# Inverse row sums of an attention step, spread over the lines of each head by way of DRAM in place of TensorE

## The chip, the cores and the metric

One core of one Trainium2 chip runs the whole kernel. The time is device microseconds of one execution. The engines are TensorE (PE; its weight loads are listed as PEld), VectorE (DVE), ScalarE (ACT), GpSimd (POOL) and the DMA queue of SyncE (SP).

## The reference

One transformer block of 8 sequences (batches here) of 512 tokens, width 256: a modulated layer norm, latent attention with 16 heads, a gated residual, a second modulated layer norm, a mixture of 16 experts (top 4, 128 seats each) with a shared expert, and a gated residual. The part that matters here is the softmax and the sum over values:

```
scores = einsum("bqhd,bkhd->bhqk", q_full, k_full) * scale
scores = where(causal, scores, -1e30)
probs  = softmax(scores, axis=-1)
attn   = einsum("bhqk,bkhd->bqhd", probs, v)
```

## The kernel before, in words

Attention is done in the latent space of 64 columns. A step treats one pair of heads of one batch: 8 steps a batch, 64 in all. p is the place of the pair in its batch (0 to 7) and g counts all steps. Tokens are in 4 tiles of 128. With the causal mask a head has four units of scores, one for each tile of queries, 512, 384, 256 and 128 keys wide; UNITS lists the eight units of a pair, widest first.

Within a step every engine runs a written order, and semaphores hold the orders together:

- PE: the projection of the rotary part of the pair after next (`q_rotary`), scores of units 3 and 4 (`scores`, L774 to L776, three products each), the projection of its latent part (`q_latent`), scores of units 5 to 7, the value products of the step before (`values`, L816), then the turning of this step's probabilities in six groups (`turn_probs`, L795; GROUPS names each group's units and bank of PSUM), then `spread_sums` (L805), then the scores of units 0 to 2 of the next step. Scores of unit 0 go into bank 0, which held group 3, and wait until DVE has copied that out; unit 1 goes into bank 1, which held group 4, and waits for ACT's copy.
- DVE: maxima of the scores (`maxima`, L1408), the rotary products of a later query, `invert_sums` (L1414), `values_out` (L1431), the copies of groups 3 and 5 (`group_out`, L1422), the low part of a query (`q_low`, L1401), maxima of the next step's first three units.
- ACT: exponentials with their row sums (`exps`, L1153), the high parts of later queries, the copies of groups 0, 1, 2 and 4 (L1162), then `sums_out` (L1170).
- POOL: for each step the sum of a rotary query (L569), `widen` (L562) and its low part (L573), and between them the scatter of the routing entries, roots and shared sums.
- SP: `move_query` carries the query of the pair after next from its staging buffer to where the scores read it, in two moves of 64 lines as soon as the latent part is ready and four of 32 lines as soon as the rotary part is (L445). Between steps it also loads and stores rows of the batch; `gate_rows` (L467) copies the gates of a batch from DRAM to DRAM. SP does all this in one order, and a wait there holds everything behind it.

The row sums become a divisor in this way. The probabilities are left unscaled; DVE inverts the eight columns of sums (`prec`, 128 x 8). POOL widens them to 128 x 512 (`wide`), each column over the 64 columns of a head. PE turns `wide` by four transposes into a bank of PSUM, where line h*64+d, column q then holds the inverse sum of query q of head h. ACT copies the bank into `rb` (which shares its memory with `th`), and DVE multiplies the values by `rb` in `values_out`, one step later (in the profile `rb` stands as `th`, and `wide` as `mid`).

After step 7 of a batch comes `middle`: products of the next batch's rows (L974), the value products and `values_out` of step 7, the output products (L945), norms and router. In the last batch the products of a next batch are missing.

Of the kernel before, what the change touches and what calls it, by code (L numbers as in the profile page):

```python
# [23 lines left out]
P = 128  # L24
B, S, H = 8, 512, 256
T = B * S
NT = S // P
# [16 lines left out]
UO = [sum(UW[:u]) for u in range(NU)]  # L44
SBANK = [0, 1, 2, 0, 1, 2, 0, 1]
# [36 lines left out]
def adaln_block(nc, x, wkva, wqnT, wqpe, wkT, wvT, wo, qgam, kgam, sgate, sup, sdown,  # L82
# [3 lines left out]
    mod_dram = nc.dram_tensor("mod_dram", (B, 4 * H), F32, kind="Internal").ap()  # L86
    h2_dram = nc.dram_tensor("h2_dram", (T + P, 2 * H), F32, kind="Internal").ap()
# [15 lines left out]
    with ExitStack() as ctx:  # L103
# [82 lines left out]
        wide = mid  # L186
        rb = th
        midT = sb("midT", [P, 3, S])
        lgT = sb("lgT", [NE, S])
        lmax = sb("lmax", [P, NT])  # L190
# [122 lines left out]
        wide_ready = sem("wide_ready")  # L313
        r_ps = sem("r_ps")
        rb_ready = sem("rb_ready")
# [83 lines left out]
        def _(sp):  # L399
# [47 lines left out]
            def move_query(b, p, fresh=False):  # L447
# [26 lines left out]

            def batch(b, n, more):
# [3 lines left out]
                move_query(n, 2)  # L479
                if more:  # L480
                    load_x(n + 1)
                move_query(n, 3)
                store_batch(b)
                move_query(n, 4)
                load_modb(n)
                move_query(n, 5)
                gate_rows(n)
                for p in range(6, NPAIR):
                    move_query(n, p)

            for p in range(NPAIR):
                move_query(0, p, p < 2)
                if p == 2:
                    load_x(1)
# [14 lines left out]
        def _(pool):  # L509
# [56 lines left out]
            def query_rotary(g, slot, w=None):  # L566
# [3 lines left out]
                if w is not None:  # L570
                    widen(w)
# [64 lines left out]
            def between(b, n, more):  # L636
# [8 lines left out]
                query_rotary(n * NPAIR + 2, 0, n * NPAIR)  # L645
                for p in range(1, NPAIR - 2):
                    query_rotary(n * NPAIR + p + 2, p % 2, n * NPAIR + p)
# [5 lines left out]
                widen(n * NPAIR + NPAIR - 2)  # L653
                widen(n * NPAIR + NPAIR - 1)
# [1185 lines left out]
```

## Time and profile before

| | us |
|---|---|
| median of 3 runs | 1194.12 (1193.44 to 1194.33) |
| the profiled execution | 1192.75 |
| its span, first to last instruction | 1190.9 |
| PE busy | 1108.2 (93%) |
| DVE busy | 780.3 (66%) |
| ACT busy | 628.1 (53%) |
| POOL busy | 477.9 (40%) |
| share of the chain that ended last: PE, DVE, ACT, POOL, DMA | 62%, 16%, 5%, 5%, 3% |

Busy time counts an engine's instructions, overlapping ones once. A matmul's end is modelled, so PE's busy share overstates how full it is; the loads of its weights (PEld) show better when it went on. In a timeline row the first number is the start in us from the first instruction of the span, the second how long the row lasts, then engine, line, operation, output<-inputs, shape, count, and in brackets how long the engine had been idle and what released it. Rows of a kind that follow one another are merged.

### The profile page before, as it was taken

What the parts mean: (1) busy time and instruction counts of PE and PEld (TensorE: products, weight loads), DVE (VectorE), ACT (ScalarE), POOL (GpSimd) and SP (SyncE); (2) the same over time, 40 slices, a digit from 0 to 9 for tenths busy, and PEclk for the clock granted to TensorE, in tenths of its full rate; (3) what the DMA queues carried; (4) which work ended last, traced back from release to release, by engine and by line L of the source; (5) the groups of instructions that cost most, each with busy time, mean ns of one, the idle gap of its engine ahead of it and who ended that gap; (6) DMA issues with size and microseconds to landing.
All of it is one profiled execution on the core that took longest, in us unless ns stands there. A gap on an engine that the chain in (4) does not pass through costs nothing.

```text
span 1190.9 us, 20543 instructions
## 1 busy us (share of the span) xinstructions
PE 1108.2 (93%) x6444; PEld 862.2 (72%) x6444; DVE 780.3 (66%) x2404; ACT 628.1 (53%) x1840; POOL 477.9 (40%) x524
## 2 busy tenths in 40 slices
PE   6699999999999999999999999999999999998792
PEld 3488777877688767877687768887688768885471
DVE  3567658774787568775777568775777378764541
ACT  2367635765377535764377625763476626762120
POOL 1223114651455324650455234641555234532364
PEclk8899999999999999999999999999999999999896
DMA  9353404450345104540345114530354114530893
GB/s 303 119 123 77 85 1 121 128 125 1 89 107 142 37 18 124 131 100 1 88 116 133 36 34 109 146 85 1 89 139 115 33 40 107 133 78 19 252 227 37
DMA packets 87551, 114.62 MB, mean 96 GB/s; under 512 B 16346, under 2 KB 51096, under 8 KB 87456
## 3 DMA queue, kind: packets, MB, share of 16 engines
q1 hardware_dynamic: 68416, 98.56, 32.8%
q0 software_dynamic: 7168, 6.20, 2.7%
q10 hardware_dynamic: 11872, 8.65, 2.6%
q8 instruction: 53, 0.87, 0.3%
q14 instruction: 42, 0.34, 0.1%
HBM read 35.56 MB, written 15.11 MB: 43 GB/s over the span
## 4 chain that ended last, share of the span: by engine, by line
PE 62%; DVE 16%; ACT 5%; issue 5%; POOL 5%; DMA 3%; SPq 2%; ACTq 1%; POOLq 0%; DVEq 0%
PE PS L816 11%; PE PS L795 9%; PE PS L776 5%; PE PS L775 5%; PE PS L774 5%; PE PS L974 3%; DVE probs L1408 3%; PE PS L945 3%; PE PS L805 2%; PE PS L924 2%; PE PS L926 2%; PE PS L744 2%; PE PS L746 2%; PE PS L745 2%; PE PS L748 2%
## 5 line engine op out<-in xcount | busy, mean ns | idle before, releaser
L1153 ACT ACTIVATE probs<-probs,nmax 128x512 f32<-128x512 f32 (+3 forms) x512 | 283.3, 554 | 170.7 <-DVE nmax L1408 167.8
L1408 DVE CUSTOM_DVE_ANT_0 probs<-PS,cmask 128x512 f32<-128x512 f32 (+3 forms) x512 | 229.3, 487 | 90.8 <-PE PS L776 90.6
L774 PE MATMUL PS<-kTh,qT 128*128 128x512 f32 (+3 forms) x512 | 177.0, 346 | 5.2 <-DMA qT<-qstage 5.2
L1162 ACT ACTIVATE pT<-PS 128x384 f32<-128x384 f32 (+3 forms) x320 | 125.3, 454 | 80.6 <-PE PS L795 80.6
L776 PE MATMUL PS<-kTh,qT 128*128 128x512 f32 (+3 forms) x512 | 165.8, 324 | 0.0
L775 PE MATMUL PS<-kTl,qT 128*128 128x512 f32 (+3 forms) x512 | 165.3, 323 | 0.0
L569 POOL TENSOR_TENSOR qr<-qr 128x512 f32<-128x512 f32 x64 | 81.5, 1274 | 206.5 <-DVE qr L1394 206.3
L795 PE MATMUL PS<-ident,probs 128*128 128x128 f32 x1280 | 158.4, 275 | 5.7 <-DVE nmax L1408 3.3
L795 PEld LDWEIGHTS PS<-ident,probs 128*128 128x128 f32 x1280 | 139.6, 140 | 19.8 <-issue 14.4
L816 PE MATMUL PS<-pT,kmat 128*64 128x512 f32 (+3 forms) x1024 | 152.0, 439 | 0.3 <-issue 0.3
L631 POOL DMA_INDIRECT tab_dram<-entry,slot x112 | 111.6, 996 | 33.1 <-issue 27.3
L945 PE MATMUL PS<-wvo,oT 128*128 128x256 f32 x512 | 121.1, 382 | 3.3 <-ACT hT L1215 3.3
L816 PEld LDWEIGHTS PS<-pT,kmat 128*64 128x64 f32 x1024 | 68.0, 136 | 76.0 <-issue 62.4
L1422 DVE COPY pT<-PS 128x512 f32<-128x512 f32 (+2 forms) x192 | 81.3, 464 | 63.2 <-PE PS L795 63.2
L573 POOL TENSOR_TENSOR qstage<-qr,qstage 128x512 fp32r<-128x512 f32 x64 | 82.5, 1289 | 75.9 <-ACT qstage L1148 75.9
L774 PEld LDWEIGHTS PS<-kTh,qT 128*128 128x128 f32 x512 | 97.0, 189 | 17.4 <-issue 7.2
L945 PEld LDWEIGHTS PS<-wvo,oT 128*128 128x128 f32 x512 | 93.0, 190 | 19.5 <-ACT hT L1215 6.3
L775 PEld LDWEIGHTS PS<-kTl,qT 128*128 128x128 f32 x512 | 97.0, 190 | 8.6 <-issue 1.7
L776 PEld LDWEIGHTS PS<-kTh,qT 128*128 128x128 f32 x512 | 97.0, 189 | 5.4
L1153 ACT ACTIVATION_READ_ACCUMULATOR probs<-probs,nmax 128x1 f32 x512 | 95.5, 186 | 0.0
L1394 DVE TENSOR_TENSOR qr<-PS,sinT_sb 64x512 f32<-64x512 f32 x128 | 88.1, 688 | 2.6
L1431 DVE TENSOR_TENSOR oT<-PS,th 128x512 f32<-128x512 f32 x64 | 44.0, 688 | 59.9 <-PE PS L816 59.9
(254 smaller groups left out, 1808.7 us busy)
## 6 DMA issues: line engine op xcount, KB each, us to landing
qT<-qstage SPq DMA_DIRECT2D x128, 256.0 KB
qT<-qstage SPq DMA_DIRECT2D x256, 128.0 KB
x_in<-in_x SPq DMA_DIRECT2D x8, 512.0 KB, 4.0
modb<-mod_dram SPq DMA_DIRECT2D x8, 512.0 KB, 4.6
h_dram<-mod_dram SPq DMA_DIRECT2D x8, 512.0 KB, 9.3
h_dram<-h SPq DMA_DIRECT2D x8, 512.0 KB, 3.3
out<-base SPq DMA_DIRECT2D x8, 512.0 KB, 3.5
pT<-in_wo SPq DMA_DIRECT2D x1, 2048.0 KB, 10.9
```

The lines of the kernel that those rows point to most:

```text
L573: pool.tensor_tensor(qstage[slot][:, 3, :], qr[:, 0, :], qstage[slot][:, 2, :].bitcast(F32), ALU.subtract).then_inc(pel_ready, 1)
L631: pool.indirect_dma_start(tab_dram[:, :], bass.IndirectOffsetOnAxis(ap=slot[:, j:j + 1], axis=0), entry[:, j, :], None, bounds_check=NE * ...
L774: pe.matmul(PS[:, bank, 0:n], qh, kTh[:, 0:n], start=True, stop=False)
L775: pe.matmul(PS[:, bank, 0:n], qh, kTl[:, 0:n], start=False, stop=False)
L776: pe.matmul(PS[:, bank, 0:n], ql, kTh[:, 0:n], start=False, stop=True).then_inc(s_ps, 1)
L795: mm = pe.transpose(PS[:, bank, col:col + P], probs[:, UO[u] + j * P:UO[u] + (j + 1) * P], ident[:])
L816: mm = pe.matmul(PS[h * KL:(h + 1) * KL, OBANK, j * P:S], kmat[:, j, 0:KL], pT[:, h, j, j * P:S], start=j == 0, stop=j == NT - 1)
L945: mm = pe.matmul(PS[:, bank, 0:H], oT[:, p, bass.ts(t, P)], wvo[:, p, :], start=p == 0, stop=p == NPAIR - 1)
L1153: act.activation(probs[:, UO[u]:UO[u] + UW[u]], probs[:, UO[u]:UO[u] + UW[u]], ACT.Exp, scale=-1.0, bias=nmax[:, u:u + 1], accum_out=psums ...
L1162: cp = act.activation(pT[:, h, 0:i + 1, bass.ts(i, P)], PS[:, bank, col:col + UW[u]].rearrange("p (j q) -> p j q", q=P), ACT.Copy)
L1394: return dve.tensor_tensor(qr[to:to + KL, 1, :], PS[frm:frm + KL, PEBANK, :], sinT_sb[frm:frm + KL, :], ALU.mult)
L1408: dve.tensor_tensor_reduce(out=probs[:, UO[u]:UO[u] + UW[u]], in0=PS[:, SBANK[u], 0:UW[u]], in1=cmask[:, S - UW[u]:S], scale=-1.0, scalar= ...
```

## The change: the diff

POOL's `widen`, PE's four transposes and ACT's copy of 128 x 512 are gone. PE now turns the eight columns themselves by one transpose (`turn_sums`), which waits for DVE's reciprocal instead of POOL; ACT copies the result, 8 lines of 128, into SBUF (`precT`, in the memory of `lgT`, two places by turns). SP writes it to a scratch tensor in DRAM, waits for the write, and reads it back twice, once for each head, each read spreading 512 numbers over 64 lines of `rb`. `values_out` waits for both reads. The sums are written by ACT in the order head, tile (UC) so that a head's rows lie together. On SP the write comes ahead of the moves of the query after next, the two reads between its first two moves and its last four. The loads and stores of rows keep their places between the steps.

```diff
+UC = [h * NT + i for h, i in UNITS]
+    sums_dram = nc.dram_tensor("sums_dram", (2, NU, P), F32, kind="Internal").ap()
-        wide = mid
+        precT = lgT[0:NU, 0:2 * P].rearrange("u (k q) -> u k q", k=2)
...
+            def sums_kept(b, p):
+                wait_alone(sp, precT_ready, b * NPAIR + p + 1)
+                sp.dma_start(sums_dram[p % 2], precT[:, p % 2, :]).then_inc(sums_out, 16)
+            def sums_spread(b, p):
+                g = b * NPAIR + p
+                wait_alone(sp, sums_out, 16 * (g + 1))
+                wait_alone(sp, oT_ready, g + 1)
+                for h in range(2):
+                    sp.dma_start(rb[h * KL:(h + 1) * KL, :],
+                                 sums_dram[p % 2, h * NT:(h + 1) * NT, :].rearrange("t q -> (t q)").partition_broadcast(KL)
+                                 ).then_inc(rb_landed, 16)
...
+            def move_query(b, p, fresh=False, sums=None):
...
                 for h in range(2):
                     move(p, 0, 0, h, h * KL, KL)
+                if sums is not None:
+                    sums_spread(b, sums)
                 wait_alone(sp, pel_ready, g + 1)
...
+            def step(b, p):
+                sums_kept(b, p)
+                if p < NPAIR - 2:
+                    move_query(b, p + 2, sums=p)
+                else:
+                    sums_spread(b, p)
...
-            def widen(g):
-                wait_alone(pool, inv_ready, g + 1)
-                pool.tensor_copy(wide[:].rearrange("p (t h d) -> p h t d", t=NT, h=2),
-                                 prec[:].rearrange("p (h t) -> p h t", h=2).unsqueeze(3).to_broadcast(
-                                     [P, 2, NT, KL])).then_inc(wide_ready, 1)
...
-            def spread_sums(g):
-                pe.wait_ge(wide_ready, g + 1)
+            def turn_sums(g):
+                pe.wait_ge(inv_ready, g + 1)
                 pe.wait_ge(pT_act, 4 * g + 2)
-                for t in range(NT):
-                    mm = pe.transpose(PS[:, RBANK, bass.ts(t, P)], wide[:, bass.ts(NT - 1 - t, P)], ident[:])
-                mm.then_inc(r_ps, 1)
+                pe.transpose(PS[0:NU, RBANK, 0:P], prec[:], ident[:]).then_inc(r_ps, 1)
...
-                                   bias=nmax[:, u:u + 1], accum_out=psums[:, u:u + 1]).then_inc(exp_ready, 1)
+                                   bias=nmax[:, u:u + 1], accum_out=psums[:, UC[u]:UC[u] + 1]).then_inc(exp_ready, 1)
...
-            def sums_out(g):
+            def sums_turned(p, g):
                 act.wait_ge(r_ps, g + 1)
-                act.wait_ge(oT_ready, g + 1)
-                act.activation(rb[:], PS[:, RBANK, :], ACT.Copy).then_inc(rb_ready, 1)
+                act.activation(precT[:, p % 2, :], PS[0:NU, RBANK, 0:P], ACT.Copy).then_inc(precT_ready, 1)
...
-                dve.wait_ge(rb_ready, g + 1)
+                dve.wait_ge(rb_landed, 32 * (g + 1))
```

## Rows read from the trace of the kernel before

**Rows 1.** The page, section 1: busy time, share of the span, instructions.

```profile
PE 1108.2 (93%) x6444; PEld 862.2 (72%) x6444; DVE 780.3 (66%) x2404; ACT 628.1 (53%) x1840; POOL 477.9 (40%) x524
```

**Rows 2.** Timeline of a plain step, the fourth of its batch: its end, and `values_out`.

```profile
499.27 1.08 DVE L1422 COPY pT<-PS 128x512 f32<-128x512 f32 x2 [0.98 <-PE PS L795]
...
499.61 0.47 PEld L805 LDWEIGHTS PS<-ident,mid 128*128 128x128 f32 x4
...
499.98 0.51 ACT L1162 ACTIVATE pT<-PS 128x384 f32<-128x384 f32 x1
500.07 0.19 PEld L774 LDWEIGHTS PS<-kTh,qT 128*128 128x128 f32 x1
...
508.75 0.69 DVE L1431 TENSOR_TENSOR oT<-PS,th 128x512 f32<-128x512 f32 x1 [0.19 <-PE PS L816]
510.42 0.69 DVE L1422 COPY pT<-PS 128x512 f32<-128x512 f32 x1 [0.98 <-PE PS L795]
```

**Rows 3.** Timeline at the end of the seventh step of a batch.

```profile
534.58 1.21 DVE L1422 COPY pT<-PS 128x512 f32<-128x512 f32 x3
534.89 0.42 PEld L805 LDWEIGHTS PS<-ident,mid 128*128 128x128 f32 x4
...
535.38 0.19 PEld L774 LDWEIGHTS PS<-kTh,qT 128*128 128x128 f32 x1
```

**Rows 4.** Groups by line and shape: count, busy us, mean ns, idle before.

```profile
L1170 ACT ACTIVATE th<-PS 128x512 f32<-128x512 f32 x64 | 39.9, 623 | 3.0 <-PE PS L805 3.0
...
L562 POOL COPY mid<-prec 128x512 f32<-128x512 f32 x64 | 39.0, 609 | 109.1 <-DVE prec L1414 109.1
...
L1162 ACT ACTIVATE pT<-PS 128x128 f32<-128x128 f32 x64 | 18.8, 294 | 0.0
```

**Rows 5.** Waits: who waited for whom, us in total, times, longest.

```profile
PEld PS L805 <- POOL mid L562: 4.4, 9, 1.4
```

**Rows 6.** Timeline at the end of the first step of a batch.

```profile
598.70 0.53 ACT L1162 ACTIVATE pT<-PS 128x384 f32<-128x384 f32 x1
...
599.27 0.19 PEld L774 LDWEIGHTS PS<-kTh,qT 128*128 128x128 f32 x1
```

**Rows 7.** Timeline at the end of the kernel's very first step.

```profile
71.10 0.47 ACT L1162 ACTIVATE pT<-PS 128x384 f32<-128x384 f32 x1
...
72.11 0.19 PEld L774 LDWEIGHTS PS<-kTh,qT 128*128 128x128 f32 x1
```

**Rows 8.** Timeline of an eighth step's end and the products after it.

```profile
548.11 0.49 ACT L1162 ACTIVATE pT<-PS 128x384 f32<-128x384 f32 x1 [0.21 <-PE PS L795]
548.13 0.47 PEld L805 LDWEIGHTS PS<-ident,mid 128*128 128x128 f32 x4
...
548.57 0.57 PEld L974 LDWEIGHTS PS<-wkva_sb,hT 128*128 128x128 f32 x3
...
555.50 0.69 DVE L1431 TENSOR_TENSOR oT<-PS,th 128x512 f32<-128x512 f32 x1 [6.44 <-PE PS L816]
```

**Rows 9.** Timeline of the last batch's eighth step.

```profile
1073.77 1.27 DVE L1422 COPY pT<-PS 128x512 f32<-128x512 f32 x3 [2.28 <-PE PS L795]
1074.10 0.49 ACT L1162 ACTIVATE pT<-PS 128x384 f32<-128x384 f32 x1 [0.21 <-PE PS L795]
...
1077.56 0.69 DVE L1431 TENSOR_TENSOR oT<-PS,th 128x512 f32<-128x512 f32 x1 [2.51 <-PE PS L816]
```

**Rows 10.** The tile `tab`, loaded once (16 KB) late in the kernel.

```profile
DMA to landing us min/median/max: 1.6/1.6/1.6
```

**Rows 11.** The tile `modb`, 512 KB from DRAM over 128 lines, eight times.

```profile
DMA to landing us min/median/max: 3.5/4.6/5.1
```

**Rows 12.** The page, section 6: DMA issues, KB each, us to landing.

```profile
h_dram<-mod_dram SPq DMA_DIRECT2D x8, 512.0 KB, 9.3
```

**Rows 13.** Timeline of SP's queue, the moves of two steps.

```profile
501.39 5.30 SPq L445 DMA_DIRECT2D qT<-qstage  x6
...
512.56 4.87 SPq L445 DMA_DIRECT2D qT<-qstage  x6
```

More of the change, by code:

```diff
@@ L312, in adaln_block @@
         inv_ready = sem("inv_ready")
-        wide_ready = sem("wide_ready")
         r_ps = sem("r_ps")
-        rb_ready = sem("rb_ready")
+        precT_ready = sem("precT_ready")
+        sums_out = sem("sums_out")
+        rb_landed = sem("rb_landed")
         pT_ps = sem("pT_ps")
@@ L478, in batch @@
                 store_rows(b)
-                move_query(n, 2)
+                step(n, 0)
                 if more:
                     load_x(n + 1)
-                move_query(n, 3)
+                step(n, 1)
                 store_batch(b)
-                move_query(n, 4)
+                step(n, 2)
                 load_modb(n)
-                move_query(n, 5)
+                step(n, 3)
                 gate_rows(n)
-                for p in range(6, NPAIR):
-                    move_query(n, p)
+                for p in range(4, NPAIR):
+                    step(n, p)
+            for p in range(2):
+                move_query(0, p, True)
             for p in range(NPAIR):
-                move_query(0, p, p < 2)
-                if p == 2:
+                step(0, p)
+                if p == 0:
                     load_x(1)
@@ L558, in roots_post, with query_rotary @@
                 root(rstd2[:, 3:], mv2[:, 3:, 1], LN_EPS, eps2, rs2_ready, 2 * b + 1)
-            def widen(g):
-                wait_alone(pool, inv_ready, g + 1)
-                pool.tensor_copy(wide[:].rearrange("p (t h d) -> p h t d", t=NT, h=2),
-                                 prec[:].rearrange("p (h t) -> p h t", h=2).unsqueeze(3).to_broadcast(
-                                     [P, 2, NT, KL])).then_inc(wide_ready, 1)
-            def query_rotary(g, slot, w=None):
+            def query_rotary(g, slot):
                 wait_alone(pool, turned_ready, g + 1)
                 pool.tensor_tensor(qr[:, 0, :], qr[:, 0, :], qr[:, 1, :], ALU.add).then_inc(rope_ready, 1)
-                if w is not None:
-                    widen(w)
                 wait_alone(pool, peh_ready, g + 1)
@@ L644, in between @@
                 counts(b, False)
-                query_rotary(n * NPAIR + 2, 0, n * NPAIR)
+                query_rotary(n * NPAIR + 2, 0)
                 for p in range(1, NPAIR - 2):
-                    query_rotary(n * NPAIR + p + 2, p % 2, n * NPAIR + p)
+                    query_rotary(n * NPAIR + p + 2, p % 2)
                     if p == 1:
@@ L788, in turn_probs @@
                     if k == 1 and not first:
-                        pe.wait_ge(rb_ready, g)
+                        pe.wait_ge(precT_ready, g)
                     if k == 5:
@@ L864, in step @@
                 turn_probs(g, first, (4, 5))
-                spread_sums(g)
+                turn_sums(g)
                 if not last:
@@ L1189, in step @@
                 group_out(g, 4)
-                sums_out(g)
+                sums_turned(p, g)
                 if p < NPAIR - 1:
```

7 lines of the change are left out of this document (1 added, 6 removed).

## The prediction

> **What bounds the kernel now.** I read the page first, then the timeline of single steps, then waits and DMA. The page has TensorE (PE) busy for 93% of the span [rows 1], so the obvious reading is that PE work taken away is time gained. The timeline says otherwise for the place where this change takes it away.
>
> A step (one pair of heads, 64 in all) ends on PE with the turning of the probabilities (L795), then the spreading of the inverse sums (L805, four transposes), then the first scores of the next pair (L774). Those first scores go into bank 0, which DVE must first have emptied by its copy of group 3 (L1422). In a plain step that copy begins at 499.27 and, at 0.69 us for 512 columns, ends at 499.96; the scores' first weight load starts at 500.07, 0.11 later [rows 2]. PE's loads of the four transposes end at 500.08, so both conditions are met together and the trace alone does not say which rules. The seventh step of a batch decides it: there the transposes' loads end at 535.31, PE stands idle, and the scores' load starts at 535.38, again 0.11 after the end of the copy (534.58 plus 0.69) [rows 3]. So 0.11 is what it takes from DVE's last element to PE's load, and in plain steps the copy already rules. The four transposes lie in the copy's shadow. Taking three away leaves PE idle there and moves nothing.
>
> **The change part by part.**
>
> *Three transposes fewer.* Four loads take 0.47 us with 0.14 for the last, so 0.11 apart [rows 2]; three are 0.33. In the plain steps, and in the seventh of a batch, this is worth 0 by the argument above. Bounds: 0, and 0.33 in each of 56 steps that go on with scores. I take 0.
>
> *The wait for POOL's widening copy (L562, 609 ns [rows 4]) becomes a wait for DVE's reciprocal.* PE's loads waited for that copy nine times, 4.4 us in all, 1.4 at most [rows 5]. Is this time gained? Most of the nine are in the first step of a batch, but there the second score's load at 599.27 starts 0.04 after ACT's copy of group 4, which empties bank 1, ends (598.70 plus 0.53) [rows 6]. An earlier first score leaves the second where it is: 0. In the very first step ACT's copy of group 4 ends at 71.57 and the second score's load starts at 72.11 [rows 7], so with 0.05 for the handover 0.5 us is to be had, once. The rest of the 4.4 us I leave in the range.
>
> *The eighth step of a batch.* Here no score follows but the products L974, whose first bank has long been free: their load starts at 548.57, just as the transposes' loads end [rows 8]. The 0.33 us is real here, 7 times, 2.3 us, if the inverse sums then arrive in time for what follows (below). The last batch has no such products; its value products need the copies of the probabilities, and those end later than the transposes: ACT's at 1074.59, DVE's at 1075.04 [rows 9]: 0.
>
> *ACT and POOL.* ACT's copy of the sums falls from 0.62 us (128x512) to about 0.29, the row of 128x128 [rows 4]. ACT then waits for DVE's maxima in either case: 0. POOL's 0.61 goes from the time in which it waits for ACT's high part of the rotary query: 0. POOL gains no work.
>
> *The new way: ACT's copy, write to DRAM, two reads of 128 KB, product on DVE (L1431).* Call A the end of ACT's small copy and L the time from A to the landing of both reads. SP issues the write, in most steps two query moves that it would issue here anyway, waits for the write, and issues the reads; the other four moves queue behind this wait. No row is like the write. Nearest: a 16 KB load on a quiet queue lands after 1.6 us [rows 10], a 512 KB load spread over partitions after 3.5 at least, 4.6 at the median and 5.1 at most [rows 11]. With 0.4 for the second read's issue, L on a quiet queue lies between 1.6 + 0.4 + 1.6 = 3.6 and, with the large load's median for the reads and its least for the write, 3.5 + 0.4 + 4.6 = 8.5. I take 2.0 for the write (nearer to the 1.6), 0.45 for the second issue, 2.3 for 128 KB (between 1.6 and 3.5, nearer the smaller), 0.25 for the handovers: L = 5.0.
>
> The fixed part of such a chain is what the Trainium skill warns of. "DMA: Bandwidth & Descriptors" (Anatomy of one DMA, fitted there on GpSimd's path) gives about 2.0 us for each DMA apart from its data, most of it the receipt of the last byte, heaviest where that goes to DRAM; by it the chain costs 4.0 plus issue and data, an estimate of 5.3 with 256 KB at its rate and 0.45 for the issue, and the last batch below would lose 0.3 more. The 1.6 us of the 16 KB load is under that figure.
>
> - Plain step: A = 499.98 + 0.51 + 0.29 = 500.78; DVE's product starts at 508.75 and could end as late as 510.42, when group 3 begins, without delaying anything [rows 2]. So L may be 8.0 for no wait and 8.95 for no harm. The reads queue behind two query moves: six moves, two of 64 lines x 1024 floats and four of half that, are issued over 5.30 us from 501.39 [rows 13], about the pace at which they drain, so the first two, half of the bytes, hold the engines for some 2.7 us, from about 502.7 if bytes start to move 1.3 us after the issue (an estimate from the 1.6 of the 16 KB load). The reads, half as much again, come after them and are in at about 506.8, A + 6. Hidden, with 2 us to spare. The last moves, issued by 506.7 now and landed some 1.6 later, come 1.5 us later still, near 509.8; the next first score needs them one step on, at 500.07 plus 11.17 (the moves' issue recurs at 512.56). Hidden as well.
> - Eighth step: A = 548.11 + 0.49 + 0.29 = 548.89; the product starts at 555.50, and 0.33 earlier when PE is ahead [rows 8]. L may be 6.3. With 5.0 it holds and the 2.3 us stand; at 8.5 each of the 7 costs 1.9 us against now.
> - Last batch: A = 1074.10 + 0.49 + 0.29 = 1074.88, and the product starts at 1077.56 [rows 9]. Nothing lies between but the value products, so this is exposed: 5.0 - 2.7 = 2.3 us lost, from 0.9 to 5.8, all on the path, as PE's output product waits for it.
> - The gate rows' copy (DRAM to DRAM, 9.3 us [rows 12]) goes out once in each of 7 batches after the fourth step's moves, and the fifth step's write and reads queue into it. I expect L near 8 there, inside the 8.95: 0, and up to 1 us in each of the 7.
>
> *Sum:* -0.5 - 2.3 + 2.3 = -0.5 on the profiled execution's 1192.75 us (span 1190.9 and 1.85 around it), so 1192.25; that execution lies 1.37 under the median of 1194.12. Like against like, the median becomes 1193.6.
>
> **The rivals.**
>
> 1. *Late reads (slower).* The write's landing in DRAM is the unknown. Point of decision: L above 6.3 in the eighth step. At L = 7 the last batch loses 4.3 and the eighth steps 7 x (0.7 - 0.33) = 2.6 in place of their gain: -0.5 + 4.3 + 2.6 = +6.4, 1200.5. At 8.5 it is +18, 1212. For it: two landings in series where one engine copy stood, and no row for the write. Against: the quiet queue's 1.6.
> 2. *Late in every step (much slower).* If SP's wait for the write holds its queue so long that L passes 8.95 in plain steps, or the last four moves land more than about 1.3 us later than I work out, DVE or PE stalls in some 48 steps: half a microsecond in each is +24, 1218. For it: SP is already busy with moves for 5.3 us of each step. Against: the 2 us to spare.
> 3. *PE is the bound (faster).* If the 0.11 us is no handover but chance, each of 56 + 7 steps gains 0.33: 63 x 0.33 = 20.8, less 2.3 and with the 0.5: -19, 1175. For it: 93% busy. Against: the same 0.11 where PE demonstrably waits.
> 4. *Quick reads (slightly faster).* L = 3.6: the last batch loses 0.9 only, and 1 us more of POOL's 4.4 comes back: -2.9, 1191.2. For it: the queue is quiet in the last batch.
> 5. *It does not do what it says:* DVE, not PE, might take the load; but DVE's instructions are the same in number and shape, so I give it nothing.
>
> **How the numbers follow.** A change below 0.2% (2.4 us) can't be told from none here. Forecast, 1193.6 with its own range 1191.7 to 1196.5: 0.48. Rival 1: 0.21. Rival 2: 0.06. Rival 3: 0.07. Rival 4: 0.15, of which two thirds are beyond the 2.4 us. The gate rows alone costing 3 to 6 us: 0.03. Faster: 0.07 + 0.10 and 0.02 from the forecast's own edge, 0.19. Slower: 0.21 + 0.06 + 0.03, 0.30. Same: 0.51. The range leaves out rival 3 and most of rival 2 and of rival 1's upper end: 1189 to 1204.
>
> **What would show it.** After: PE's loads before the first score end about 0.33 earlier and PE is idle until 0.11 after the group 3 copy; plain steps still 11.15 to 11.2 us apart; L974 starts 0.33 us earlier after the eighth step's group 5; DVE's product waits for PE, not for a DMA, everywhere but in the last batch, where it waits some 2 us for the reads. Wrong would be: plain steps shorter than 11.1 us (rival 3), DVE's product released by a DMA in eighth steps (rival 1) or plain steps, or the first score released by its queries' landing (rival 2).

## The result: 0.3% slower, with most steps as predicted

| | before | after |
|---|---|---|
| median of 13 runs each, side by side, us | 1193.44 (1191.32 to 1198.65) | 1197.09 (1192.77 to 1201.71) |
| the profiled execution, us | 1192.75 | 1197.41 |
| its span, us | 1190.9 | 1194.8 |
| mean granted clock of TensorE in it | 0.981 | 0.977 |

The ratio is 1.0027, 95% interval 1.0017 to 1.0037: about 3.2 us slower, where no measurable change was forecast. The time lies inside the range given (1189 to 1204), beyond the forecast's own range (to 1196.5).

The page after, section 1, beside [rows 1]:

```profile
PE 1099.5 (92%) x6252; PEld 839.9 (70%) x6252; DVE 780.6 (65%) x2404; ACT 604.1 (51%) x1840; POOL 440.4 (37%) x460
```

PE has 192 matmuls and as many loads less (8.7 us of busy time), ACT 24.0 us less, POOL 37.5. The kernel is not shorter for it.

**A plain step after**, timeline (start, duration, engine, line, operation, in brackets the idle time before and its end); the same step as [rows 2]. L822 is the load of the one transpose, L792 that of the first score, L1437 DVE's copies of groups 3 and 5, L1185 ACT's small copy, L453, L448 and L461 on SP the write, the query moves and the two reads, L1446 DVE's product.

```profile
499.18 1.27 DVE L1437 COPY pT<-PS 128x512 f32<-128x512 f32 x3 [0.98 <-PE PS L813]
499.52 0.09 PEld L822 LDWEIGHTS PS<-ident,prec 128*8 128x8 f32 x1
499.99 0.19 PEld L792 LDWEIGHTS PS<-kTh,qT 128*128 128x128 f32 x1 [0.38 <-DMA qT<-qstage]
...
500.26 0.25 ACT L1185 ACTIVATE lgT<-PS 8x128 f32<-8x128 f32 x1
500.59 0.29 SPq L453 DMA_DIRECT2D sums_dram<-lgT  x1
501.30 1.36 SPq L448 DMA_DIRECT2D qT<-qstage  x2
503.00 1.13 SPq L461 DMA_DIRECT2D th<-sums_dram  x2
504.31 2.64 SPq L448 DMA_DIRECT2D qT<-qstage  x4
508.66 0.69 DVE L1446 TENSOR_TENSOR oT<-PS,th 128x512 f32<-128x512 f32 x1 [0.19 <-PE PS L832]
...
511.14 0.19 PEld L792 LDWEIGHTS PS<-kTh,qT 128*128 128x128 f32 x1 [0.37 <-issue]
```

The transpose's load ends at 499.61, and PE stands until 499.99: 0.12 after the end of DVE's first copy (499.18 plus 0.69). The row names the landing of the queries as the last release. In this step, whose moves have a load of 512 KB right behind them, that landing (499.95) and the signal of the copy (499.88) come together. For the other first scores of third to sixth steps the queries are in 0.25 to 2.05 us ahead (1.2 to 4.0 in the kernel before), and PE still waits until 0.12 behind the copy: the copy rules, but the new way has taken up much of the queries' lead. The step is 11.15 us long (499.99 to 511.14), as before. The reads are issued by 504.13, and DVE's product waits for PE's value products, not for them.

**An eighth step after**, beside [rows 8]. The products L990 (L974 before) begin at 548.12, right behind the transpose, and DVE's product waits for PE:

```profile
548.01 0.09 PEld L822 LDWEIGHTS PS<-ident,prec 128*8 128x8 f32 x1
548.12 4.07 PEld L990 LDWEIGHTS PS<-wkva_sb,hT 128*128 128x128 f32 x16
...
548.42 0.27 ACT L1185 ACTIVATE lgT<-PS 8x128 f32<-8x128 f32 x1
...
555.05 0.69 DVE L1446 TENSOR_TENSOR oT<-PS,th 128x512 f32<-128x512 f32 x1 [6.11 <-PE PS L832]
```

That wait is 6.11 us where it was 6.44: the 0.33 us is gained.

**The last batch after**, beside [rows 9]: ACT's copy ends at 1072.67, the write goes out at 1072.70, the reads 1.21 later, and DVE's product starts at 1077.85. L is 5.2 us, and the wait is 4.93 us for the reads instead of 2.51 for PE: 2.4 lost.

```profile
1072.40 0.27 ACT L1185 ACTIVATE lgT<-PS 8x128 f32<-8x128 f32 x1
1072.70 0.27 SPq L453 DMA_DIRECT2D sums_dram<-lgT  x1
1073.91 1.43 SPq L461 DMA_DIRECT2D th<-sums_dram  x2
...
1077.85 0.69 DVE L1446 TENSOR_TENSOR oT<-PS,th 128x512 f32<-128x512 f32 x1 [4.93 <-DMA th<-sums_dram]
```

**The gate rows.** Their copy goes out in the fourth step of a batch, and the reads of the step after it come late: DVE's product (one step on) waits for them, and then PE's first score for its queries, whose last moves queue behind the reads:

```profile
521.62 0.69 DVE L1446 TENSOR_TENSOR oT<-PS,th 128x512 f32<-128x512 f32 x1 [1.95 <-DMA th<-sums_dram]
...
523.55 0.50 PE L792 MATMUL PS<-kTh,qT 128*128 128x512 f32 x1 [1.31 <-DMA qT<-qstage]
```

The waits of the whole kernel (who waited for whom: us, times, longest). Of the first row's eight, one is the last batch's 4.93; of the second's, one of 5.2 us is at the start and was there before:

```profile
DVE oT L1446 <- DMA th<-sums_dram: 19.3, 8, 4.9
...
PE PS L792 <- DMA qT<-qstage: 15.0, 8, 5.2
```

So there are 2.0 to 2.6 us of DVE's waiting in each of six batches and 0.8 in a seventh, and 1.1 to 2.4 us of PE's in six, that are new. And yet they cost next to nothing in this execution: in five of the six batches the sixth and seventh steps together are as long as before within 0.1 us (12.42 + 11.70 us in this batch, against 11.15 + 13.0), because the seventh had 1.85 us of other waiting in it (below, e9); in the remaining batch, where PE waits 2.4 us, they are 0.4 longer.

**Where the 3.95 us of span went.** From the ninth step's first score to the last product the two executions take 890.07 us before and 890.13 after. Up to the ninth step the change loses 0.22: the kernel's first score comes 1.40 later (60.98 for 59.58 us), in code that the change does not touch, and the first batch's steps take 1.18 less. Behind the last product, in code that the change does not touch, the kernel takes 117.00 us instead of 113.34: 3.66 of the 3.95. The windows of that stretch, first of before, then of after (window, its length, busy us of PE, PEld, DVE, ACT, POOL with counts, granted clock of TensorE as a share of 2.4 GHz, share and speed of the DMA engines):

```profile
1075.00:1085.00 10.00, 9.85 (x51) 7.85 (x52) 4.54 (x13) 0.46 (x1) 0.23 (x1) 1.00 0.00 0
...
1095.00:1105.00 10.00, 7.20 (x19) 3.02 (x18) 9.15 (x34) 0.92 (x3) 3.12 (x8) 1.00 0.16 53
1105.00:1115.00 10.00, 6.90 (x32) 5.12 (x32) 5.52 (x14) 0.53 (x1) 1.58 (x2) 0.66 0.82 231
1115.00:1125.00 10.00, 7.53 (x37) 5.21 (x36) 5.35 (x10) 1.85 (x6) 8.29 (x8) 1.00 1.07 314
1125.00:1135.00 10.00, 9.65 (x47) 6.95 (x47) 3.72 (x10) 2.58 (x9) 3.70 (x4) 1.00 0.93 306
```

```profile
1075.00:1085.00 10.00, 7.86 (x40) 6.49 (x37) 4.49 (x12) 0.00 (x0) 0.00 (x0) 1.00 0.08 28
...
1095.00:1105.00 10.00, 8.99 (x20) 3.94 (x20) 8.88 (x34) 0.85 (x2) 3.33 (x8) 0.83 0.16 53
1105.00:1115.00 10.00, 6.10 (x28) 4.46 (x29) 5.89 (x14) 0.60 (x1) 1.23 (x1) 0.68 0.76 212
1115.00:1125.00 10.00, 7.45 (x30) 5.17 (x29) 4.17 (x6) 0.38 (x1) 7.89 (x7) 0.84 1.08 297
1125.00:1135.00 10.00, 8.38 (x37) 5.46 (x36) 3.53 (x10) 3.30 (x11) 2.60 (x3) 0.97 0.80 246
```

A window with clock c was at 1.2 GHz for 2 x (1 - c) of its length: 6.8 us before (the window of 0.66), 3.4 + 6.4 + 3.2 + 0.6 = 13.6 after. Ahead of the last of these stretches PE had waited for ACT. ACT issues 32 loads of expert weights there and copies the first expert's rows behind them (L1320 before, L1335 after). Before:

```profile
1119.76 0.38 ACT L1320 ACTIVATE wvo<-PS 128x256 f32<-128x256 f32 x1 [14.23 <-PE PS L1072]
1120.20 1.45 PE L1080 MATMUL PS<-pT,wvo 128*128 128x352 f32 x4 [0.69 <-ACT wvo L1320]
```

After, with a pair of issues that takes 1.97 us where the other pairs of that line take 0.84, and an issue near the end of the burst that takes 0.96 where the others of its line take 0.5:

```profile
1115.80 1.97 ACTq L1328 DMA_DIRECT2D oT<-in_edown  x2
...
1120.03 0.96 ACTq L1325 DMA_DIRECT2D oT<-in_eup  x1
...
1122.18 0.38 ACT L1335 ACTIVATE wvo<-PS 128x256 f32<-128x256 f32 x1 [16.05 <-PE PS L1088]
1122.62 2.71 PE L1096 MATMUL PS<-pT,wvo 128*128 128x352 f32 x4 [1.40 <-ACT wvo L1335]
```

Set side by side from the last product on, the two executions show how much of the 3.66 us is the clock's. At the end of the first stretch at 1.2 GHz after, PE is 1.6 us behind, but it then waits for DVE in either kernel and 0.3 is left. The second adds 0.5. The first expert's four products, in the third, take 1.3 us more (2.71 for 1.45), and 0.2 follow. That makes 2.3 us. The other 1.3 had come in front of these products, where PE waited longer for the gathered rows and for ACT's copy. After that the difference goes up to 4.2 and ends at 3.66.

Over all runs the mean granted clock was 0.9785 in 97 runs of the kernel before and 0.9768 in 13 of the kernel after: 2 x (1 - clock) x span gives 51.2 and 55.5 us at 1.2 GHz. 4.3 us at half speed are worth up to 2.1 us (an estimate).

### The profile page after: what moved, and what is told of

It is laid out like the page before. It is cut to its first block, busy times and chain, and to the rows that moved or that the text cites. A ratio compares the mean times of both kernels' runs of the same rounds, so it can differ in the third digit from the quotient of the medians.

```text
span 1194.8 us, 20431 instructions
## 1 busy us (share of the span) xinstructions
PE 1099.5 (92%) x6252; PEld 839.9 (70%) x6252; DVE 780.6 (65%) x2404; ACT 604.1 (51%) x1840; POOL 440.4 (37%) x460
## 4 chain that ended last, share of the span: by engine, by line
PE 67%; DVE 10%; DMA 6%; ACT 5%; SPq 3%; issue 3%; POOL 3%; ACTq 2%; POOLq 0%; DVEq 0%
PE PS L832 10%; PE PS L813 9%; PE PS L792 6%; PE PS L794 6%; PE PS L793 6%; PE PS L961 3%; PE PS L990 3%; PE PS L969 3%; DMA sums_dram<-lgT 2%; PE PS L940 2%; PE PS L762 2%; PE PS L942 2%; PE PS L764 2%; PE PS L763 2%; PE PS L765 2%
## 5 line engine op out<-in xcount | busy, mean ns | idle before, releaser
L792 PE MATMUL PS<-kTh,qT 128*128 128x512 f32 (+3 forms) x512 | 177.9, 347 | 21.0 <-DMA qT<-qstage 15.0
L813 PEld LDWEIGHTS PS<-ident,probs 128*128 128x128 f32 x1280 | 139.9, 140 | 12.1 <-issue 10.1
L792 PEld LDWEIGHTS PS<-kTh,qT 128*128 128x128 f32 x512 | 96.9, 189 | 49.7 <-issue 23.8
L1437 DVE COPY pT<-PS 128x512 f32<-128x512 f32 (+2 forms) x192 | 81.2, 464 | 57.7 <-PE PS L813 57.6
L1446 DVE TENSOR_TENSOR oT<-PS,th 128x512 f32<-128x512 f32 x64 | 44.0, 688 | 73.0 <-PE PS L832 53.7
```

Source lines behind the costliest of these rows:

```text
L792: pe.matmul(PS[:, bank, 0:n], qh, kTh[:, 0:n], start=True, stop=False)
L813: mm = pe.transpose(PS[:, bank, col:col + P], probs[:, UO[u] + j * P:UO[u] + (j + 1) * P], ident[:])
```

## The experiments

Ratios are to the kernel before, timed beside each; 0.001 is 1.2 us. Two questions: which part of the new way costs, and where the clock's part comes from.

### The last step: e1, e2

e1 is the changed kernel with the very last step done the old way (POOL, four transposes, ACT's large copy):

```diff
+                if g == B * NPAIR - 1:
+                    pe.wait_ge(wide_ready, 1)
...
+                        mm = pe.transpose(PS[:, RBANK, bass.ts(t, P)], wide[:, bass.ts(t, P)], ident[:])
```

> The changed kernel, but the very last step (eighth of the last batch) spreads its sums the old way: POOL widens, PE turns four times, ACT copies. Theory T (the loss is the last batch's exposed way through DRAM, and what PE's standing still there does to its clock afterwards): DVE's last product starts about 2.4 us earlier than in the changed kernel, the steps keep their gain, and the time is 2 to 3 us under the kernel before, some 5 to 6 under the changed one. Rival R1 (the added DMA traffic and SP's waits cost time all over): no more than 1 us better than the changed kernel. Rival R2 (the low-clock stretches at the start and the end are chance and come in every kernel alike): 2.4 us better than the changed kernel and no more.

Measured: 1194.53 us, ratio 1.0003 (0.9990 to 1.0016). 

e2 is the reverse: the kernel before, with only the last step by way of DRAM.

```diff
+            sp.dma_start(sums_dram, precT).then_inc(sums_out_d, 16)
+            sp.wait_ge(sums_out_d, 16)
...
-                dve.wait_ge(rb_ready, g + 1)
+                if g == B * NPAIR - 1:
+                    dve.wait_ge(rb_landed, 32)
```

> The kernel before, with the way through DRAM in the very last step alone (and the sums' columns in the new order). Theory T: DVE's last product waits for the reads for some 4.9 us in place of 2.5 for PE, and the kernel is 2.4 to 4 us slower than before. R1: the same as before within 1 us, since one step's traffic is nothing. R2: +2.4 us and no more, with the low-clock stretches of the tail as often as in the kernel before.

Measured: 1196.08 us, ratio 1.0022 (1.0009 to 1.0036), 2.6 us. Its last product, timeline:

```profile
1081.49 0.69 DVE L1457 TENSOR_TENSOR oT<-PS,th 128x512 f32<-128x512 f32 x1 [4.68 <-DMA th<-sums_dram]
```

The two agree: the exposed round trip of the last batch is worth 2.4 us in the trace and 2.6 to 2.9 by the ratios, put in or taken out. That is what R2 gave, and the least that the theory gave to e2; e1 did not bring the 5 to 6 us of the theory. Without it the changed kernel is only level with before, while the prediction's other terms make it 2.8 us faster. Something else takes 3 us.

### The shadow: e3, e4

Both turn the group of bank 0 ahead of the group of bank 2, so that DVE empties bank 0 earlier, and move ACT's high part of the later rotary query (`rotary_high`) behind the copies and the sums. e3 does it to the changed kernel, e4 to the kernel before.

```diff
-GROUPS = [((0,), 3), ((1,), 4), ((2, 3), 2), ((4,), 0), ((5,), 1), ((6, 7), 3)]
+GROUPS = [((0,), 3), ((1,), 4), ((4,), 0), ((2, 3), 2), ((5,), 1), ((6, 7), 3)]
```

> The changed kernel, with group 3 (the one in bank 0, DVE's) turned by PE ahead of the group of units 2 and 3, and ACT's high part of the rotary query behind the copies and the sums, so that the next first score no longer waits for DVE's copy. Shadow theory: the three transposes taken away now count, plain steps fall from 11.15 us to about 10.85, some 40 to 48 of them, 12 to 14 us under the changed kernel. Rival (PE has no more to give, or the next gate, ACT's copy into bank 1, sits right behind): plain steps 11.05 to 11.15, at most 4 us.

> The same exchange of groups and the same move of the rotary query in the kernel before, with its four transposes. Shadow theory: PE's loads run without a gap from the last group through the four transposes to the next scores, so plain steps stay at 11.12 to 11.15 us and the time within 1.5 us of the kernel before. Rival (the exchange itself brings the time, not the transposes it uncovers): as much as in the changed kernel with the exchange, 10 us or more.

Measured: e3 1195.18 us, 1.0006 (0.9991 to 1.0021); e4 1207.72 us, 1.0118 (1.0100 to 1.0135). e3, the end of a plain step, timeline:

```profile
498.82 0.69 DVE L1438 COPY pT<-PS 128x512 f32<-128x512 f32 x1 [0.65 <-PE PS L814]
499.49 0.09 PEld L823 LDWEIGHTS PS<-ident,prec 128*8 128x8 f32 x1
499.62 0.19 PEld L793 LDWEIGHTS PS<-kTh,qT 128*128 128x128 f32 x1
```

e4, the end of the same step:

```profile
504.09 0.69 DVE L1423 COPY pT<-PS 128x512 f32<-128x512 f32 x1 [0.65 <-PE PS L796]
504.77 0.47 PEld L806 LDWEIGHTS PS<-ident,mid 128*128 128x128 f32 x4
505.20 0.19 PEld L775 LDWEIGHTS PS<-kTh,qT 128*128 128x128 f32 x1
```

With the copy out of the way the first score follows the transpose without a gap, and the plain step is 10.83 us: 0.32 shorter, the price of the three transposes. With four transposes (e4) it stays mostly at 11.13 to 11.17 (11.3 to 11.5 in third steps): the copy is done at 504.78 and the transposes' loads rule. So the shadow is shown: in the kernel before the four transposes and DVE's copy end together, and only both taken away give the time. What e3 gained in plain steps it gave back at the gate rows: there the first score of the seventh step waits up to 3.3 us for its queries. Its mean clock over 12 runs is also the lowest of all kernels, 0.9717, which by the sum above is 12 us more at 1.2 GHz than in the changed kernel. e4 lost for a reason that nobody foresaw: ACT's high part comes later, POOL's low part waits for it, then come the scatter's four entries and the roots, which end 9.3 us after the seventh step's first score instead of 7.9, and the seventh step becomes 14.4 to 15.6 us where it was 13.0.

### The gate rows: e5, e6

The copy of the gate rows goes out after the eighth step's reads: e5 in the changed kernel, e6 in e1.

```diff
-                gate_rows(n)
                 for p in range(4, NPAIR):
                     step(n, p)
+                gate_rows(n)
```

> The changed kernel, with the copy of the gate rows issued after the eighth step's reads in place of after the fourth step's moves, so that no step's write and reads queue behind it. Theory T (PE's standing still costs twice: the wait, and stretches at half clock that follow it): DVE's product no longer waits some 2 us for the reads in the sixth step nor PE 1 to 2.4 us for the queries' landing in the seventh; these waits were covered (the seventh step ends with POOL's roots in either case), so by themselves they give 0 to 1 us, but with fewer low-clock stretches in the middle of the run the time falls 1 to 2 us under the changed kernel. Rival (the clock falls by chance, whatever the waits): the same time as the changed kernel within 0.7 us, at the same mean clock.

> The kernel of the first experiment (last step's sums by PE) with the gate rows' copy moved in the same way: both places where the way through DRAM is late are gone. Theory T: what is left is the gain of the eighth steps and of the first step, 2.8 us, at a mean clock like that of the kernel before: 1191 to 1192 where before is 1194. Rival (the clock falls by chance): 1193 to 1194, with a mean clock under that of the kernel before.

Measured: e5 1195.97 us, 1.0019 (1.0003 to 1.0034); e6 1192.76 us, 0.9990 (0.9974 to 1.0005). PE's new waits for queries are all gone. Of DVE's for the reads one of 0.6 us is left in e5, beside the last step's, and two of up to 1.0 in e6. The seventh step is 13.0 us long again, as before: the waits had been covered. Still both kernels come out 1.1 and 1.8 us lower than without the move (medians 1197.09 to 1195.97 and 1194.53 to 1192.76), which no interval resolves. A cause can be read in other profiles: after a long wait for the queries the clock sometimes falls. e13 (below), a seventh step, first a row of its timeline, then of its windows:

```profile
260.58 0.47 PE L792 MATMUL PS<-kTh,qT 128*128 128x512 f32 x1 [2.58 <-DMA qT<-qstage]
```

```profile
260.00:264.00 4.00, 3.42 (x13) 3.05 (x14) 2.68 (x13) 1.71 (x5) 3.09 (x4) 0.74 0.60 135
264.00:268.00 4.00, 4.00 (x20) 3.50 (x20) 1.89 (x8) 1.50 (x6) 1.83 (x3) 0.83 0.91 180
```

PE stood idle for 2.58 us, and then ran at 1.2 GHz for 2 x (0.26 + 0.17) x 4 = 3.4 us. Such stretches stand in the profiles of e1 (1), e3 (3), e11 (1), e13 (3) and e15 (2), each at or right behind this wait of 1.8 to 3.3 us (in one case of e15 the wait is for DVE's copy, which late reads had held up), and make that seventh step 12.5 to 13.9 us where it otherwise is 11.1 to 12.4. None is in those of e5 and e6, which have no such wait. But e4, which sends nothing by DRAM, has three as well, behind waits of 2.2 us for DVE's maxima; and other waits for queries of 1.8 to 2.4 us, the changed kernel's own among them, are followed by none. So a long wait of PE is followed by a stretch at 1.2 GHz in some executions, whatever it waits for. How often is not known: the mean clocks of e5 (0.9768) and e6 (0.9765) are not above those of the changed kernel (0.9768) and e1 (0.9760).

### What ends the seventh step: e9

The kernel before, with POOL's roots for the next batch ahead of the sixth step's scatter instead of behind it:

```diff
+                    if more and p == NPAIR - 3:
+                        root_h1(n + 1)
                     scatter(b, p)
-                if more:
-                    root_h1(n + 1)
```

> The kernel before, with POOL's roots for the next batch's norm ahead of the sixth step's scatter instead of behind it. This tests what covered the seventh step's waits: if POOL's roots set the end of that step, it falls from 13.0 to about 11.1 us, 6 times, 10 to 12 us in all. If something else sets it (ACT, the transposes), 0 to 3 us.

Measured: 1184.52 us, 0.9917 (0.9898 to 0.9937). The roots run before the scatter's four entries and end 3.7 us after the seventh step's first score (520.70 in this batch) instead of 7.9; seventh steps take 11.49 us instead of 13.0. The end of the roots, first in the kernel before (seventh step from 522.38), then in e9:

```profile
529.23 1.05 POOL L542 TENSOR_TENSOR rstd<-rstd,mhalf 128x4 f32<-128x4 f32 x1
```

```profile
523.31 1.05 POOL L542 TENSOR_TENSOR rstd<-rstd,mhalf 128x4 f32<-128x4 f32 x1
524.56 1.10 POOL L631 DMA_INDIRECT tab_dram<-entry,slot  x1 [0.19 <-issue]
```

This is what covered the waits at the gate rows: in the kernel before the seventh step waits anyway for POOL's roots.

### The clock: e11, e10, e12

e11 is the changed kernel with 22 transposes that nobody reads while PE waits for the last reads, to keep PE busy there.

```diff
+                    if not pre:
+                        for k in range(22):
+                            pe.transpose(PS[:, 3, 0:P], ident[:], ident[:])
```

> The changed kernel, with 22 more transposes of the identity (nobody reads them) in the last batch, where PE stands idle for the sums' landing. The wait itself stays, DVE's product starts when the reads land. Theory T: with PE busy there the half-clock stretch between 1080 and 1100 us is gone, and the time falls by about 1 to 1.7 us at the same chain of waits. Rival (that stretch is chance, or set by what comes later): the stretch is there as before and the time is the changed kernel's within 0.7 us.

Measured: 1198.60 us, 1.0040 (1.0027 to 1.0053): no gain. PE is busy through the wait,

```profile
1077.15 2.57 PE L1000 MATMUL PS<-ident 128*128 128x128 f32 x22
1079.58 2.64 PE L961 MATMUL PS<-wvo,oT 128*128 128x256 f32 x11
```

and its clock stays at 2.4 GHz until 1108. But then it falls twice for 6.8 us, 13.6 in all as in the changed kernel, and from the last product to the end it takes 117.9 us. The early stretch of the changed kernel is gone, but the whole is as long and no time is gained: filling the idle time of the last step does not give the clock back.

e10 gives the changed kernel three more transposes in each step, of the same columns; e12 is the kernel before with one transpose instead of four from the second step on (three quarters of the divisors are then old ones; nothing goes by DRAM).

```diff
+                for t in range(1, NT):
+                    pe.transpose(PS[0:NU, RBANK, bass.ts(t, P)], prec[:], ident[:])
```

```diff
-                for t in range(NT):
+                for t in range(NT if g == 0 else 1):
```

> The changed kernel with three more transposes of the same eight columns behind the one it needs (into the bank that nothing reads), so that PE has four again in each step; all else stays. Theory (the 0.33 us in which PE now idles at the end of each step is what lowers its granted clock over the whole run): plain steps stay 11.15 us, eighth steps get 0.33 longer (+2.3 us in all), the mean granted clock goes back from 0.9768 to about 0.979, and the time stays near 1197, as the clock gives back about 2. Rival (the clock falls for another reason, the new way's DMAs or the start of the run): clock 0.976 to 0.977, time 1199.3.

> The kernel before with one of the four transposes of the widened sums instead of four, from the second step on; three quarters of the divisors are then old ones, which is the part of the computation left out. POOL's copy, ACT's copy and the waits stay, and nothing goes by DRAM. The prediction's terms alone: plain steps 11.15 us as before, eighth steps 0.33 shorter, so 2.3 us faster: 1191.7. Theory (PE's idle 0.33 us in each step lowers the granted clock): mean clock near 0.977 instead of 0.9787, and the gain is eaten: 1193 to 1194. Rival (the lower clock comes from another part of the new way): clock 0.9787, 1191.7.

Measured: e10 1198.87 us, 1.0044 (1.0026 to 1.0061), mean clock 0.9758; e12 1193.42 us, 0.9989 (0.9976 to 1.0002), mean clock 0.9778. e10 did what the rival said: the 0.33 us returned in eighth steps, and no clock came back. So PE's idle 0.33 us in each step is not what lowers the clock. e12's steps are those of the changed kernel (plain 11.15, eighth steps 0.33 shorter), so by the steps it should have come 2.3 us under before. It came 1.3 us under, and the interval (-2.9 to +0.2 us) holds both.

### Behind the last product: e13, e14, e15

The trace shows 16 KB blocks of PE's program being loaded, one for every 250 or so of its instructions. In the profile after one is loaded 37.9 us after the last product, at the time of ACT's long issue; in the profile before at 12.1. e13 (changed kernel) and e14 (kernel before) add two waits, already met, to each of PE's steps, to move those blocks:

```diff
+                for _ in range(2):
+                    pe.wait_ge(inv_ready, g + 1)
```

> The changed kernel with two more waits on PE in each step, for a semaphore already reached (128 instructions, so that the 16 KB blocks of PE's program end where those of the kernel before do). Theory (a block load amid ACT's burst of weight loads holds an issue up): the block comes some 12 us after the last product again, the issue of 1.0 to 1.6 us near 33 to 38 us is gone, PE's wait for ACT's first copy falls from 1.4 us or more towards 0.5 to 0.8, and with it a half-clock stretch; time 1197 less 1 to 2.5: 1194.5 to 1196. Rival (the block load is chance, the burst is held up by something else): the long issues stay, 1197 or, if the waits cost anything, 1197 to 1199.

> The kernel before with the same two waits in each step, which put the blocks of PE's program where those of the changed kernel lie. Theory: a block load 33 to 38 us after the last product, an issue of ACT of over 1 us beside it, PE's wait for ACT's first copy 1.2 us or more; 1194 plus 1 to 2.5: 1195 to 1196.5, steps unchanged. Rival: no such issue, 1194; steps longer by what two waits cost, if anything.

Measured: e13 1202.27 us, 1.0052 (1.0031 to 1.0072); e14 1196.54 us, 1.0010 (0.9996 to 1.0024). The blocks moved otherwise than worked out: to 31.3 us in e13, still among ACT's issues, and to 1.8 us in e14. So the edit did not make the comparison that it was for. What can be said: in all eleven profiles in which a block falls among ACT's issues (the changed kernel, e1, e3, e5, e6, e8, e11, e12, e13, e15, e16), an issue of 0.96 to 1.56 us stands within 0.4 us of it; in the other six (before, e2, e4, e9, e10, e14) none stands at that place. Others of that length come near the end of the burst without a block (1.28 us in e10). That a block load holds up an issue is therefore likely; that it makes the kernel slower is not shown: e14, with no long issue, takes 115.9 us from the last product to the end, and has 3.4 us more at 1.2 GHz there than before. e13 lost time in its steps: in its profile PE's waits for queries are 1.1 to 3.3 us, with the three stretches told of above.

e15 takes the copy from behind the burst: in the changed kernel the eighth expert's loads are issued after ACT's copy of the first expert's rows.

```diff
-            for e in range(RE):
+            for e in range(RE - 1):
...
             rows_out(0)
+            load(RE - 1)
```

> The changed kernel with ACT's copy of the first expert's rows ahead of the eighth expert's four loads instead of behind them (1.8 us of issues less before the copy). Theory (PE's idle time behind that copy, and the half clock after it, are where the time went): PE's wait for the copy falls to 0.5 us or less, the tail is 1 to 3 us shorter; 1194 to 1196. Rival (the clock falls there whatever PE waits): only the wait itself, 0.7 us or less: 1196.5.

Measured: 1197.14 us, 1.0020 (1.0006 to 1.0035). PE's wait there falls from 1.40 to 0.47 us:

```profile
1129.10 1.24 PE L1096 MATMUL PS<-pT,wvo 128*128 128x352 f32 x2 [0.47 <-ACT wvo L1335]
```

but the median is within 0.1 us of the changed kernel's, and its ratio 0.8 us lower with an interval of 1.8 either way. The gain of 1 to 3 us that the theory had is not seen; the 0.7 of the rival can't be told from nothing. (The profiled execution, 1203.19, is the longest of its runs and says nothing on the usual tail.)

### All together: e8, e16

e8 is e6 with e3's order and e9's early roots; e16 is e8 with e15's late load. Nothing else is in them.

> The changed kernel with its last step the old way, the group of bank 0 turned ahead of the group of bank 2 with DVE's rotary products behind it, the copy of the gate rows after the eighth step's reads, and POOL's roots ahead of the scatter of the sixth step. Theory: the 0.32 us of each plain step that the first of these gave, and that the seventh step took back, now stays, as POOL's roots no longer end that step: plain steps 10.83 us, seventh near 11; time 1192.8 - 9.5 (the roots) - 40 x 0.32 = 1170, or up to 1176 if the granted clock falls to 0.972 as it did with that order. Rival (another wait, the landing of the queries or POOL's next piece, takes the 0.32 back in the seventh step): 1182 to 1185, no better than the kernel before with POOL's roots moved (1184.5).

> The fastest version so far (last step the old way, group of bank 0 first, gate rows after the eighth step, POOL's roots early: 1169.8) with ACT's first copy ahead of the eighth expert's loads. Theory: 1 to 3 us faster, 1167 to 1169. Rival: 1169.5.

Measured: e8 1169.79 us, 0.9789 (0.9770 to 0.9808); e16 1168.83 us, 0.9774 (0.9753 to 0.9794). Plain steps mostly take 10.82 to 10.88 us, seventh 11.49. The transposes saved by the change are worth 0.32 us in each plain step after all, once DVE's copy no longer covers them and POOL's roots no longer take them back. Both versions are faster than the kernel before and the kernel after; the two can't be told from each other. The kernel before with e3's order and e9's early roots, four transposes kept, was not timed; that the transposes count here rests on e3 against e4. The page of e16, section 1:

```profile
PE 1087.7 (93%) x6255; PEld 838.1 (72%) x6255; DVE 780.2 (67%) x2404; ACT 605.9 (52%) x1840; POOL 442.2 (38%) x461
```

## Why the prediction was wrong

By its own steps:

- *Three transposes are worth nothing in plain steps.* Right: 11.15 us before and after, and e3 against e4 shows the reason to be the one given. Rival 3 is out.
- *The wait for POOL: 0.5, once.* Right in size: the first two steps together take 0.52 us less in the profile (22.59 for 23.11). The first alone is 1.35 shorter (10.60 for 11.95), but it also starts 1.40 later, at another place of the clock's changes; e14, the old way with the same stretches at 1.2 GHz there, takes 23.22 for the two.
- *Eighth steps, 7 x 0.33.* Right: 48.15 to 48.43 us from their first score to that of the next batch, for 48.49 to 48.74, and 0.30 to 0.42 less in each.
- *ACT and POOL: 0.* Right for the steps; POOL's 37.5 us less shortened nothing.
- *L = 5.0 in the last batch, 2.3 us lost.* Right: 5.2 and 2.4, and L is 4.8 to 5.3 in the eight kernels whose last step goes by DRAM. By the Trainium skill ("DMA: Bandwidth & Descriptors", Anatomy of one DMA) the estimate had been 5.3, the 0.25 for handovers counted in; the trace lies between the two. The parts were off: the write was done 1.2 us after its issue, not 2.0, and the two reads took 3.9 us from the first issue to the product, not 2.75 (0.45 had been taken for the second issue; both together took 1.43). Rivals 1 and 4 are out: in all seven eighth steps DVE's product waits for PE, 6.11 us.
- *Gate rows: L near 8, so 0.* The size was wrong: L was 10.0 (from 511.66 to 521.62), DVE waited 2.0 to 2.6 us in each of six batches, and PE then 1.1 to 2.4 for its queries, which the prediction named as a mark of rival 2; in plain steps the queries came in time, and near 509.8 as worked out (509.86). The cost in the steps was still 0 but for 0.4 us in one batch, for a reason that it did not see: POOL's roots end the seventh step 1.85 us later than PE could (e9). In some executions a stretch at 1.2 GHz follows such a wait, which the prediction did not price.
- *The sum, -0.5.* This is the step that failed. Its terms are confirmed but for the gate rows', and from the first score to the last product the kernel is 1.11 us faster in the profile. But the sum put everything outside the steps at nothing, TensorE's clock with it, and gave no reason. In the profile 5.06 us are lost there: 1.40 ahead of the first score and 3.66 behind the last product, of which some 2.3 go with 6.8 us more at 1.2 GHz. That the time still lies in the range is luck: the range was made wide for late reads in eighth steps, which did not come.

What the experiments make of the 3.2 us, each from a ratio: terms of the steps without the last batch, -2.8 (predicted; the eighth steps and the first two are read off the trace); left over in e6, which has nothing else of the change, +1.6 (-1.2 measured); the gate rows' collision, e1 against e6, +1.6; the last batch, the kernel after against e1, +2.9 (each rounded). The last is shown, by e2 as well. The other two are each no larger than their intervals (about 1.9 and 2.4 us either way), so their split stays open. That the remainder goes with TensorE's clock is read from the mean over the runs (0.9768 against 0.9785, up to 2.1 us); what lowers it is not settled. PE's idle time in the steps (e10) is ruled out as its main cause; filling that of the last step (e11) and moving ACT's late copy (e15) brought nothing. That it belongs to the new way is likely, though no experiment takes it apart. Over all runs the mean clock is 0.9757 in the eleven kernels that send the sums by DRAM in their steps (107 runs; 0.9717 to 0.9780 by kernel), and 0.9778 in the five others beside the kernel before (47 runs; 0.9756 in e4, which has its own long waits, 0.9778 to 0.9792 in the rest). In the profiles the time from the last product to the end is 114.7 to 119.6 us in the eleven (two of them have e15's edit there) and 113.3 to 116.0 in the six. Against it stand e12 and e14, which send nothing by DRAM and come out 1.0 and 1.2 us above what their steps make, both within their intervals.

## What to carry to other kernels

Where two engines reach a meeting point together, taking work from one gives nothing; look for the other's share and for the next thing behind it before counting the gain (here a copy on DVE, then roots on POOL: taken together they gave 2%, each alone 0.8% at most, or a loss). A round trip by DRAM cost 5 us here where nothing lay beside it, so the last turn of a loop deserves a way of its own. And a sum over steps to a few us in 1200 is only as good as the rest is steady: here the runs of one kernel differ by 9 us, much of it with TensorE's clock, and the profile shows its changes ahead of the steps and behind them.

## What was not expected of the hardware

- The same program's runs follow the granted clock: in the changed kernel's 13 runs 0.001 of mean clock less went with 1.0 us more (correlation -0.92), in the 97 of before with 0.6 (-0.66).
- A small write of 4 KB to DRAM was done, and the reads behind it issued, 1.21 us after its issue; two reads that spread 2 KB over 64 lines each took 1.43 us to issue on a quiet queue.
- 16 KB blocks of PE's program go through the DMA engines at run time, and where one fell among ACT's weight loads, an issue that elsewhere takes 0.4 to 0.5 us took 0.96 to 1.56. The Trainium skill ("Runtime: NRT & Kernel Launch", Instruction fetch mechanics) has such refills in blocks of 16 KiB, 256 instructions, on a DMA queue of their own, and calls the cost of crossing a block mostly hidden; the size agrees with the trace (about 250 recorded PE instructions from one to the next); what a refill does to other issues the page does not say.
